# Scores of a 16-head attention as four 32-row tiles in four PSUM banks

## The diff under test

The score products contract over 32 rows each. For each half c of the width four products, on row groups 0 to 3, go to banks 0 to 3, one bank for each row group; all four score tiles of a batch are issued together, ahead of everything else of the pass. The queries (QP) are spread over two copies instead of eight. Turned tiles, keys, values and outputs take banks 4 to 7 in turn while the attention lasts. The pass becomes: four scores, two turned tiles, keys, two turned tiles, values, outputs. Other stages keep all eight banks in turn.

```diff
-    attention("d", 4, 0)
+    for i in range(NB + 1):
+        if i < NB:
+            out.extend([("dS", i, s) for s in range(4)])
+        if i > 0:
+            out.extend([("dPT", i - 1, s) for s in range(2)])
+        if i + 1 < NB:
+            out.append(("dK", i + 1))
+        if i > 0:
+            out.extend([("dPT", i - 1, s) for s in range(2, 4)])
+        if i + 1 < NB:
+            out.append(("dV", i + 1))
+        if i > 0:
+            out.append(("dO", i - 1))
...
+def bank_of_jobs():
+
+    order = job_order()
+    attending = range(order.index(("dS", 0, 0)), order.index(("dO", NB - 1)))
+    out, used, ring = {}, [0] * 8, 0
+    for i, job in enumerate(order):
+        if job[0] == "dS":
+            b = job[2]
+        else:
+            b = 4 + ring % 4 if i in attending else ring % 8
+            ring += 1
+        out[job] = (b, used[b])
+        used[b] += 1
+    return out
...
-    JOBS = {name: (i % 8, i // 8) for i, name in enumerate(job_order())}
+    JOBS = bank_of_jobs()
...
+    QP = KQV[:, 2048:2560].rearrange("p (b c g n) -> p b c g n", b=2, c=2, g=2)
...
+        def attention_rows(wk, wv):
+
+            for i in range(NB + 1):
+                if i < NB:
+                    pe.wait_ge(S("d_qd_ready"), i + 1)
+                    written(pe, ("dK", i))
+                    for s in range(4):
+                        claim(pe, ("dS", i, s))
+                    for c in range(2):
+                        for s in range(4):
+                            at = slice(32 * s, 32 * s + 32)
+                            ins = pe.matmul(bank(("dS", i, s))[:, c * SK:(c + 1) * SK], QP[at, i % 2, c, :, :],
+                                            KT[at, i % 2, c, :], start=True, stop=True)
+                            if c:
+                                ins.then_inc(filled(("dS", i, s)), 1)
+                if i > 0:
+                    for s in range(2):
+                        p_transpose("d", 4, i - 1, s)
+                if i + 1 < NB:
+                    keys("d", wk, i + 1)
+                if i > 0:
+                    for s in range(2, 4):
+                        p_transpose("d", 4, i - 1, s)
+                if i + 1 < NB:
+                    values("d", wv, i + 1)
+                if i > 0:
+                    b = i - 1
+                    for s in range(4):
+                        written(pe, ("dPT", b, s))
+                    written(pe, ("dV", b))
+                    ps = claim(pe, ("dO", b))
...
-        attention("d", d_wk, d_wv, 4, 0)
+        attention_rows(d_wk, d_wv)
...
+                if p == "d":
+                    for c in range(2):
+                        ins = pool.tensor_tensor(QP[:, b % 2, c], over(FV[:, c, tok], 2), each(hmask[:, 14:16], SQ),
+                                                 ALU.mult)
+                    ins.then_inc(S("d_qd_ready"), 1)
+                    return
```

More of the change, by code:

```diff
@@ L559, in search, with keys, values @@
                 pe.matmul(ps[:, 0:8], onesf[:], cnt[:], start=True, stop=True).then_inc(filled(("tot", s)), 1)
-        def keys_values(p, wk, wv, i):
+        def keys(p, wk, i):
             fm((p + "K", i), wk, 0, CTX, slice(i * SK, (i + 1) * SK))
+        def values(p, wv, i):
             ps = claim(pe, (p + "V", i)).rearrange("p (c n) -> p c n", c=2)
@@ L570, in keys_values, with p_transpose @@
             ins.then_inc(filled((p + "V", i)), 1)
+        def keys_values(p, wk, wv, i):
+            keys(p, wk, i)
+            values(p, wv, i)
+        def p_transpose(p, n_s, b, s):
+            ps = claim(pe, (p + "PT", b, s))
+            pe.wait_ge(S(p + "_diag"), n_s * b + s + 1)
+            for pr in range(2):
+                for kc in range(2):
+                    at = pr * 256 + kc * P
+                    ins = pe.matmul(ps[:, at:at + P], PR[:, (n_s * b + s) % 4, at:at + P],
+                                    inv_diag[p][:, b % 2, 2 * s + pr, :], start=True, stop=True)
+            ins.then_inc(filled((p + "PT", b, s)), 1)
@@ new lines, in attention_rows @@
+        def attention_rows(wk, wv):
[29 more added lines that the diff above has]
+                    for c in range(2):
+                        for kc in range(2):
+                            for s in range(4):
+                                j = 4 * c + s
+                                ins = pe.matmul(ps[32 * s:32 * s + 32, c * P:(c + 1) * P],
+                                                VB[:, b % 2, kc, 32 * j:32 * j + 32],
+                                                PT[:, s, c * 256 + kc * P:c * 256 + (kc + 1) * P],
+                                                start=(kc == 0), stop=(kc == 1))
+                    ins.then_inc(filled(("dO", b)), 1)
@@ L589, in pv @@
                 ins.then_inc(filled((p + "O", b)), 1)
[L591 to L600, removed]
             for i in range(NB + 1):
@@ L616, in attention @@
                     if i > 0:
-                        p_transpose(i - 1, s)
+                        p_transpose(p, n_s, i - 1, s)
                     if steps and i < NB and s < 2:
@@ L1025, in keys_values @@
             if b >= 2:
-                finished(act, (p + "S", b - 2, n_s - 1))
+                for i in range(n_s):
+                    finished(act, (p + "S", b - 2, i))
             copy_fm((p + "K", b), KT[:, b % 2], bias2(kb))
@@ L1933, in block_diagonal @@
                 if b >= 2:
-                    finished(pool, (p + "S", b - 2, n_s - 1))
+                    for s in range(n_s):
+                        finished(pool, (p + "S", b - 2, s))
                 if b % 4 == 0:
```

## The program it belongs to

```python
q = jnp.einsum('bsd,hdk->bhsk', query, Wq) + bq[None, :, None, :]
k = jnp.einsum('bsd,hdk->bhsk', key, Wk) + bk[None, :, None, :]
v = jnp.einsum('bsd,hdk->bhsk', value, Wv) + bv[None, :, None, :]
scores = jnp.einsum('bhqk,bhmk->bhqm', q, k) / jnp.sqrt(jnp.asarray(D_K, q.dtype))
scores = jnp.where(mask == 0.0, jnp.asarray(-1000000000.0, scores.dtype), scores)
attn = jax.nn.softmax(scores, axis=-1)
h = jnp.einsum('bhqm,bhmk->bhqk', attn, v)
h = h.transpose(0, 2, 1, 3).reshape(query.shape[0], query.shape[1], N_UNITS)
return h @ Wo + bo
```

## The kernel as it stood

| | |
|---|---|
| time, median of 3 | 636.58 us (636.48 to 643.29) |
| profiled execution | 637.22 us, span 635.4 us, mean granted clock 0.934 |
| TensorE products busy | 563.4 us, 89% of the span |
| VectorE busy | 450.0 us, 71% |
| ScalarE busy | 270.7 us, 43% |
| GpSimd busy | 143.6 us, 23% |
| chain that ended last | PE 69%, DVE 20%, ACT 5%, issue 4% |
| L613 (scores), L598 (turned tiles) in that chain | 6%, 5% of the span |

### Its profile

The page is one execution under the profiler, slowest core; times in us unless marked ns, Lnnn a source line. Parts: engine busy times, 40 slices in busy tenths (PEclk is TensorE's granted clock), DMA queues, the critical chain, the costliest instruction groups (busy, mean ns, idle before and its releaser), DMA issues.

```text
span 635.4 us, 12848 instructions
## 1 busy us (share of the span) xinstructions
PE 563.4 (89%) x5102; PEld 492.1 (77%) x5102; DVE 450.0 (71%) x1183; ACT 270.7 (43%) x563; POOL 143.6 (23%) x151
## 2 busy tenths in 40 slices
PE   5799999789998877899897899997899958899997
PEld 4578988668875655788686788887789958689987
DVE  3877687878574866546984678767786944998873
ACT  3345566424335744465221644452234211635351
POOL 0232322300010310000002667852000000445320
PEclk9969999769999977779999999999799977899999
DMA  8930000000020002100008100000010000232101
GB/s 291 411 126 2 2 2 2 3 1 1 2 67 1 1 2 55 31 1 3 2 0 349 49 2 0 2 2 2 0 68 2 2 3 0 68 123 77 67 1 34
DMA packets 8395, 29.43 MB, mean 46 GB/s; under 512 B 1808, under 2 KB 3472, under 8 KB 6032
## 3 DMA queue, kind: packets, MB, share of 16 engines
q1 hardware_dynamic: 8336, 28.61, 12.5%
HBM read 28.08 MB, written 0.52 MB: 45 GB/s over the span
## 4 chain that ended last, share of the span: by engine, by line
PE 69%; DVE 20%; ACT 5%; issue 4%; POOL 1%; DMA 0%; SPq 0%; DVEq 0%; ACTq 0%
PE psum L541 19%; PE psum L522 14%; PE psum L642 6%; PE psum L613 6%; PE psum L598 5%; DVE RC L1433 5%; PE psum L568 4%; PE psum L553 4%; PE psum L532 3%; PE psum L585 3%; DVE PR L1531 1%; PE psum L513 1%; ACT RC L1018 1%; DVE PR L1799 1%; PE psum L698 1%
## 5 line engine op out<-in xcount | busy, mean ns | idle before, releaser
L1018 ACT ACTIVATE RC<-BIG,nbias 128x2048 bf16<-128x2048 uint16 x31 | 62.0, 2001 | 41.6 <-DVE nbias L1381 37.9
L1433 DVE TENSOR_SCALAR RC<-BIG,cand 128x2048 bf16<-128x2048 uint16 x93 | 67.4, 780 | 0.0
L1939 POOL TENSOR_TENSOR KQV<-FV,hmask 128x256 f32<-128x256 f32 (+1 forms) x32 | 28.7, 919 | 141.6 <-DVE FV L1597 141.6
L553 PEld LDWEIGHTS psum<-onesb,RC 128*128 128x128 bf16 x1488 | 43.4, 97 | 20.1 <-issue 11.8
L553 PE MATMUL psum<-onesb,RC 128*128 128x1 bf16 x1488 | 45.6, 164 | 11.9 <-DVE RC L1433 10.2
L613 PE MATMUL psum<-KQV 128*128 128x256 f32 x192 | 52.8, 402 | 1.8 <-issue 1.8
L1052 ACT ACTIVATE PR<-PR,nmx 128x256 f32<-128x256 f32 x64 | 32.0, 500 | 41.6 <-DVE nmx L1536 41.5
L1912 DVE TENSOR_TENSOR BIG_r<-RC,BIG_r 128x512 fp32r<-128x512 f32 x32 | 45.0, 1456 | 5.9 <-ACT BIG_r L1267 5.9
L1950 POOL TENSOR_SCALAR BIG<-ident,rinv 128x128 f32<-128x128 f32 x64 | 37.8, 602 | 33.5 <-DVE rinv L1513 32.6
L1989 POOL TENSOR_TENSOR CTX_r<-RA,CTX_r 128x2048 fp32r<-128x2048 f32 x3 | 14.2, 4721 | 113.1 <-DVE CTX_r L1334 113.1
L613 PEld LDWEIGHTS psum<-KQV 128*128 128x128 f32 x192 | 34.2, 196 | 6.8 <-issue 3.8
(11 more groups left out here) (264 smaller groups left out, 1351.7 us busy)
## 6 DMA issues: line engine op xcount, KB each, us to landing
RA<-in_fw SPq DMA_DIRECT2D x8, 1024.0 KB, 4.8
RC<-in_ffn_w SPq DMA_DIRECT2D x2, 1024.0 KB, 11.6
RA<-in_lin_w SPq DMA_DIRECT2D x2, 1024.0 KB, 17.9
CTX<-in_ctx SPq DMA_DIRECT2D x1, 1792.0 KB, 16.2
rows<-in_rows SPq DMA_DIRECT2D x1, 1738.0 KB, 7.2
RB<-in_mask SPq DMA_DIRECT2D x2, 512.0 KB, 5.6
RC<-in_eq_w SPq DMA_DIRECT2D x1, 1024.0 KB, 4.9
RC<-in_ek_w SPq DMA_DIRECT2D x1, 1024.0 KB, 7.0
```

The source lines that it names most:

```text
L553: ins = pe.matmul(ps[:, q:q + 1], smask[:, q, i * P:(i + 1) * P], onesb[:], start=(i == 0), stop=(i == 15))
L1018: act.activation(smask[:, 0, :], KEY[:, 0, :], ACT.Sign, bias=nbias[:], accum_out=signs[:])\
L1433: dve.tensor_scalar(smask[:, q, :], key(q, phase), cand[:, q:q + 1], None, ALU.is_lt)\
```

## Timing with the edit

Slower: a run takes 1.5% more time than it did.

The changed kernel took 645.3 us (median of 4, 642.75 to 650.64) beside 638.07 us for the kernel before: a ratio of 1.0146, 95% interval 1.0095 to 1.0198. It is slower by 1.5%, outside the range that was given. Ahead of this attention all kernels here do the same products, and yet that part took between 343.9 and 353.8 us from execution to execution, so kernels are compared by their ratios and by the attention's own stretch of the trace, from its first scores to its last outputs, which is called the stage.

The account below looks back on a forecast made before the run. TensorE bounds ordinary passes of the second layer's attention; after the change, a loop through VectorE and the keys' bank does. 1.2 us gained and 1.1 lost make no change: 636.4 us, range 633.0 to 640.0.

Parts of the forecast that it names:

- four row tiles overlap: Scores of an ordinary pass: 3.6 us become about 1.0, so TensorE alone would need 9.1 us a pass.
- the pass would not get this time: Ordinary pass: outputs wait for the bank of the next keys, free 2.93 us after the last masked score tile starts.
- Without this wait: Case with the bank wait absent: passes fall to 10.2 us and the kernel to 629.5 us.
- the pass with the 4.17 us weight cast: Already VectorE's at 13.3 us from outputs to outputs; the wait for the keys adds 1.1 us.
- the ordinary pass at full clock: Loop through scores, VectorE's score tiles, key bank and outputs: 11.4 us instead of 11.7; four passes gain 0.3 each.
- The sum at full clock: Over the attention's passes: 1.2 us gained, 1.1 lost, so no change.
- a side path to about 648 us: Lower clock while TensorE waits about 2 us a pass, costing like non-overlapping tiles (648 us); slower by over 1%: 0.12.

## Afterwards

### Why the prediction was wrong

The main cause: the change left TensorE idle in a stage that it had filled, and the idle time lowered its clock. The stretch from the first scores to the last outputs of this attention went from 97.0 to 107.8 us. With the idle time filled by products that nothing reads, and every wait of the changed kernel left in, the stretch took 98.6 us at a granted clock of 1.00 throughout. So 9.1 of the 10.7 us are the clock, and only 1.6 are the new order of work and its waits. This is read from the stretch in the traces: the whole filled kernel took 0.4% more than the kernel before (interval 0.2% less to 1.0% more), the changed one 1.5% and, measured again, 1.0%, which points the same way but is not clear of the noise. Behind the stretch the filled kernel also gives back 1.7 us (190.3 us to the end against 188.6).

The table has the stretch in six kernels, in us: the one before; the changed one; the changed one with all work taking the eight banks in turn again; the changed one with TensorE's idle time filled; with both edits; and the changed one with each score product over all 128 rows again.

| | ends of the 1st to the 8th batch's outputs, us apart | sum | granted clock |
|---|---|---|---|
| before | 20.4, 11.7, 13.3, 11.7, 11.7, 11.7, 10.6, 5.9 | 97.0 | 1.00 |
| changed (the same in two executions) | 23.1, 11.7, 14.7, 12.9, 13.2, 13.3, 11.4, 7.3 | 107.8 | 0.81 to 0.90, one 1.00 |
| eight banks in turn | 22.2, 10.8, 14.3, 10.8, 13.1, 11.5, 11.5, 7.1 | 101.2 | 0.80 to 0.94, two 1.00 |
| idle time filled | 20.4, 11.7, 14.4, 11.7, 12.3, 11.7, 10.6, 5.9 | 98.6 | 1.00 |
| both | 19.4, 10.8, 14.3, 10.8, 12.3, 10.8, 10.6, 6.0 | 94.9 | 1.00 |
| scores over 128 rows | 23.0, 14.1, 14.3, 14.1, 15.8, 14.1, 13.8, 8.0 | 117.2 | 1.00 in five, 0.73 to 0.91 in three |

Point by point:

- Right: that four row tiles overlap. At full clock the scores of a batch took 1.08 us; with products over all 128 rows in the same order they took 3.65 us, and the kernel 658.4 us. The Trainium skill ("TensorE: Matmul & The Clock Gate", section "Measured speedup vs the span model") gives 3.07 times for four row tiles of another width; 3.65 over 1.08 is 3.4 here, so the trace agrees roughly.
- Right: that the pass would not get this time, because the outputs' bank is the one that the next batch's keys hold, and ScalarE frees it only after the last exponentials. The outputs waited 14.2 us for it over six passes. With eight banks in turn that wait was gone, and a pass without other trouble took 10.8 us. Without this wait 10.2 us and a kernel of 629.5 us were forecast. But then the outputs waited for VectorE's copy of the last turned tile, 15.0 us over the stage against 5.8, and the kernel took 638.05 us, with the idle time filled as well 632.33.
- Right, in part by luck: that the pass with the 4.17 us weight cast, bound by VectorE, would grow from 13.3 to 14.4 us. It took 14.36 at full clock, and the outputs started 3.09 us after the last masked score tile instead of 2.15, as the wait for the keys has it (3.08 in the changed kernel, without the products that fill). But with eight banks in turn, where no output waits for keys, the same pass still took 14.3 us. There the cast took 5.16 us, because it ran beside more of a GpSimd subtraction (see the last section). So undoing the banks gives nothing back in this pass.
- A small miss: the ordinary pass at full clock. 11.4 us were forecast, a gain of 0.3 in each of four passes; 11.7 were measured, no gain at all. The forecast took VectorE's 5.0 us from first to last score tile from the pass with the cast; in an ordinary pass of the changed order it is 5.2. The first turned tile behind the scores took 1.10 us, not 0.89, and ScalarE waited 0.81 instead of 0.62 us for the third tile's maxima, because the keys now stand ahead of the third turned tile that frees its buffer. The sum at full clock was forecast as no change and came out at 1.6 us more: 1.1 in the pass with the cast, and 0.6 in the fifth batch's, where VectorE stood still beside a second GpSimd subtraction.
- Wrong, the step that failed: the sum was made at full clock, with nothing in it for a lower one. That term measured 9.1 us. That TensorE would wait about 2 us a pass was in the forecast, and a lower clock through it was kept as a side path to about 648 us, within the chance of 0.12 for a slower kernel. What speaks for the choice is that the kernel before kept a clock of 1.00 through a pass with 1.6 us of idle time and one with 2.3. But the passes between them were full; in the changed kernel every pass had such a wait. The Trainium skill ("TensorE: Matmul & The Clock Gate", section "A second HAM failure mode: psum-queue depth-cycling") tells of a bf16 kernel that goes round its PSUM banks: TensorE is idle for a little between groups of products, often enough that its clock goes back and forth. This trace agrees in float32, with 0.81 to 0.90 in seven of eight windows and 1.00 in all once the idle time was filled.
- Missed: the first pass. All four score tiles of a batch come at once, so TensorE reaches the second batch's scores early and waits 3.9 us for its keys (1.8 before). The sixteen product records of turned tiles behind the scores then took 3.71 us; with the wait filled they took 1.98. The first batch's window grew from 20.4 to 23.1 us, and filling the wait gave all of it back.
- Something came back later. From the last outputs to the end of the span the kernel took 191.9 us before and 188.6 after; the first projection of the next block ran 48 records in 8.57 us before, 6.01 after: in the kernel before, the clock fell right behind this attention (0.81 in the next 10 us), and in the changed kernel it was 1.00 there. So 10.7 us lost in the stage, 3.3 back behind it, 0.5 ahead of it: the 6.9 us between the spans.

Still open is whether 32-row products weigh in the clock beyond making the pass shorter. With scores over all 128 rows and the same 14.2 us of waits, five of eight windows kept a clock of 1.00 and three fell to 0.73 to 0.91. Of six waits of 2.3 to 2.7 us ahead of the outputs, four had slow scores behind them in the changed kernel and one in that kernel. The two explanations, less work in the array or a larger share of idle time, were not separated; the products that filled the idle time changed both.

### What to carry to other kernels

Speeding up the engine that bounds a stage pays only as far as the next limit, and on TensorE it can cost more than it saves: work out the idle time that the faster pass will have, and give it a price at half clock, above all where it comes in every pass. When banks are split between kinds of work, follow each ring round once and ask which job holds the bank that the next one needs, and what frees it. A few products that nothing reads, put where TensorE waits, tell in one run how much of a loss is clock and how much is the wait itself, if they end no later than what TensorE waits for. Here one pass came close to that limit: it was busy for 14.33 of 14.36 us. Where the kernel's time varies as much as the effect, read the answer from the length of the stage in the trace.

### What the runs showed of the hardware that was not expected

- Products that nothing reads shortened the stage: with 106 more matmul records (5208 against 5102) it took 9.1 us less.
- The clock pattern repeats: two executions of the changed kernel, which reached the stage 2.1 us apart, had the same granted clock in each of their windows and the same pass lengths within 0.02 us (0.05 in the first).
- Some operations of VectorE stand still until a GpSimd subtraction beside them ends. The 128 by 2048 cast in the third batch's pass took 4.17 us in the kernel before and 5.17 with eight banks in turn and the idle time filled, while one of the same size took 1.22 to 1.67 us in the second batch's pass. In every kernel it ended 1.07 to 1.09 us after the subtraction. The small operation on the maxima, most often 0.17 us, took 1.02 us in the kernel before and 1.86 us in the one with both edits, and ended 0.03 us after the subtraction in both. The masking, whose scores come from PSUM, kept its 0.48 us beside the same subtraction. The timeline of the kernel with both edits:

```profile
...
383.69 4.52 POOL L2056 TENSOR_TENSOR RC_r<-RC,BIG_r 128x2048 fp32r<-128x2048 f32 x1
...
384.12 5.17 DVE L1655 CAST RB_r<-RC 128x2048 fp32r<-128x2048 f32 x1
...
408.81 4.51 POOL L2056 TENSOR_TENSOR RC_r<-RC,RB_r 128x2048 fp32r<-128x2048 f32 x1
...
410.56 0.48 DVE L1615 CUSTOM_DVE_ANT_0 PR<-psum,RB,rany 128x256 f32<-128x256 f32 x1 [1.27 <-PE psum L613]
...
411.49 1.86 DVE L1620 TENSOR_SCALAR nmx<-rmx 128x2 f32<-128x2 f32 x1
...
```

The second pair makes the 12.3 us pass among those of 10.8. In the kernel before, the same wait fell in a pass that TensorE bound, which took 11.7 us as its neighbours did.
